# Loads of split query and key rows issued inside the projection stage of a four-layer network

### What is the reference?

```python
xm = xn * (1.0 + sc_a[:, None, :]) + sh_a[:, None, :]
qkv = (xm @ Wqkv).reshape(b, t, 3, H, hd).transpose(2, 0, 3, 1, 4)
q, k, v = (qkv[0], qkv[1], qkv[2])
scores = jnp.einsum('bhqd,bhkd->bhqk', q, k) * scale
scores = jnp.where(causal, scores, -jnp.inf)
attn = jax.nn.softmax(scores, axis=-1)
out = jnp.einsum('bhqk,bhkd->bhqd', attn, v)
x = x + gt_a[:, None, :] * _attention(xm, Wqkv, Wproj, bproj)
```

### What does the change do?

The rows of ones (and of the causal step) are now issued at the beginning of the projection, in one transfer for all three slots. After the write of each group SyncE issues the loads that a table, EARLY, names for it: all of group 0 and of group 1 in eight quarters, each behind a wait for the write of its own group. Group 2, which loaded in steps 3 to 6 of the attention, loads in steps 0 to 3; the bias rows move to steps 1 and 3, and the wait for all writes to step 4. From step 7 on the loads are as before. TensorE's wait for the rows of ones has the new count.

```diff
--- before.py
+++ after.py
@@ -343,6 +343,8 @@
               ("4", xg, NG, 1), ("5", xadd, 2 * B, GB)]
         LN_OF = {0: 0, 1: 2, 2: 4}
 
+        EARLY = [(), (0,), (1, 2), (3, 4), (5,), (6,), (7,), ()]
+
         V_PART = [(0, 2), (2, 1), (3, 1)]
         V_READY = [1, 1, 2, 3]
 
@@ -462,38 +464,34 @@
                         dst = tile[lo + at:lo + at + n * dh, r, :, :].rearrange("p g t -> p (g t)")
                         sp.dma_start(dst, src[skip[k] * dh:(skip[k] + n) * dh, :]).then_inc(tl[r], 16)
 
-                half = NG // 2
-                for s in range(half + G_MAIN):
-                    write_parts(Step(NG, s))
-
-
-                sp.wait_ge(wrq[0], WR_BASE[l.n] + 16 * l.halves * half // 2)
-                sp.wait_ge(wrk[0], WR_BASE[l.n] + 16 * l.halves * half // 2)
                 if l.n == 0:
                     sp.wait_ge(x0, B)
                 else:
                     sp.wait_ge(s2, S2_BASE[l.n])
                 for e in range(e_n):
                     lo = l.half * e + l.extra
-                    for r in range(3):
-                        sp.dma_start(TK[lo:lo + 2, r, :, :],
-                                     ones_b[:, :].unsqueeze(1).to_broadcast([2, 8, GT])).then_inc(ones_k, 16)
-                        if l.causal:
-                            for i, tile in enumerate((TQ, TK)):
-                                sp.dma_start(tile[lo - 1:lo, r, :, :],
-                                             step_rows[:, i, :].unsqueeze(1).to_broadcast([1, 8, GT]))\
-                                    .then_inc(ones_k, 16)
-                for s in range(half, NG):
-                    load_rows(0, 0, s - half)
-                    write_parts(Step(NG, s + G_MAIN))
-
-                for r in range(2):
-                    sp.wait_ge(wrq[r], WR_END[l.n])
-                    sp.wait_ge(wrk[r], WR_END[l.n])
+                    sp.dma_start(TK[lo:lo + 2, :, :, :].rearrange("p r g t -> p (r g) t"),
+                                 ones_b[:, :].unsqueeze(1).to_broadcast([2, 24, GT])).then_inc(ones_k, 16)
+                    if l.causal:
+                        for i, tile in enumerate((TQ, TK)):
+                            sp.dma_start(tile[lo - 1:lo, :, :, :].rearrange("p r g t -> p (r g) t"),
+                                         step_rows[:, i, :].unsqueeze(1).to_broadcast([1, 24, GT])).then_inc(ones_k, 16)
+
+
+                def written(g):
+
+                    for wr in (wrq, wrk):
+                        sp.wait_ge(wr[g % 2], WR_BASE[l.n] + 16 * l.halves * (g // 2 + 1))
+
+                for g in range(NG):
+                    write_parts(Step(NG, g + G_MAIN))
+                    for n in EARLY[g]:
+                        if n % GB == 0:
+                            written(n // GB)
+                        load_rows(n // GB, n // GB, n % GB)
+
                 if stop == "p1":
                     break
-
-                load_rows(1, 1, 0)
 
                 def load_gates(g, r):
 
@@ -508,8 +506,6 @@
                                  .partition_broadcast(128)).then_inc(bri[r], 16)
 
                 sp.wait_ge(vp, NG * (l.n + 1))
-                load_biases(0, 0)
-                load_biases(1, 1)
                 if l.gated:
                     sp.wait_ge(xt, NG * (LN_OF[l.n] + 1))
 
@@ -523,9 +519,20 @@
                             lo = l.half * e + l.extra
                             dst = TQ[lo:lo + 2, u // GB, :, S * (u % GB):S * (u % GB) + S]
                             sp.dma_start(dst, MT[16 * e:16 * e + 16, r, :]).then_inc(mrow[r], 16)
-                    if st.fixed is None or st.fixed + 1 < B - GB:
-
-                        if st.mod(-1, GB) == 0 and st.past(2 * GB - 1):
+                    if st.fixed is not None and st.fixed < GB:
+                        if st.fixed == 0:
+                            written(2)
+                        load_rows(2, 2, st.fixed)
+                    if st.fixed in (1, 3):
+                        load_biases(st.fixed // 2, st.fixed // 2)
+                    if st.fixed == 4:
+
+                        for r in range(2):
+                            sp.wait_ge(wrq[r], WR_END[l.n])
+                            sp.wait_ge(wrk[r], WR_END[l.n])
+                    if st.fixed is None or 2 * GB <= st.fixed + 1 < B - GB:
+
+                        if st.mod(-1, GB) == 0:
                             sp.wait_ge(s2, S2_BASE[l.n] + l.banks * GB * (st.div(-1, GB) - 1))
                         load_rows(st.div(-1, GB) + 1, st.mod(-1 - GB, 12) // GB, st.mod(-1, GB))
                     if l.gated and st.fixed in (0, GB):
@@ -1583,7 +1590,7 @@
                 if stop == "p1":
                     return
 
-                pe.wait_ge(ones_k, 16 * (18, 24, 27)[l.n])
+                pe.wait_ge(ones_k, 16 * (6, 8, 9)[l.n])
 
                 def mask_halves(first, later):
```

### What does the profiler show before the change?

How to read it: one execution, slowest core, us unless ns; L and a number is a source line. 1 busy time by engine, 2 the same in 40 slices (tenths; PEclk the granted TensorE clock), 3 DMA queues, 4 the chain that set the end, 5 groups by cost and what they waited for, 6 DMA issues and landing times.

```text
span 1014.9 us, 25468 instructions
## 1 busy us (share of the span) xinstructions
PE 786.9 (78%) x8620; PEld 566.7 (56%) x8620; DVE 653.7 (64%) x1786; ACT 528.4 (52%) x1139; POOL 423.2 (42%) x648
## 2 busy tenths in 40 slices
PE   4988989887428999987996428888866738888897
PEld 1566666674316777765774316656544426565565
DVE  3688888968436777746208547778768836675520
ACT  3434444426424666674546516667745826665453
POOL 6656666657531222224437601111134833334442
PEclk8889898987957999998998857999985969999799
DMA  6711111002486566511212774666100686671124
GB/s 156 212 37 47 47 46 46 2 1 68 111 209 106 108 115 119 92 26 55 71 42 70 205 138 83 105 112 108 35 2 0 195 227 143 155 168 56 46 70 117
DMA packets 61082, 95.06 MB, mean 94 GB/s; under 512 B 10270, under 2 KB 44590, under 8 KB 56366
## 3 DMA queue, kind: packets, MB, share of 16 engines
q1 hardware_dynamic: 60974, 93.63, 40.5%
HBM read 71.48 MB, written 21.12 MB: 91 GB/s over the span
## 4 chain that ended last, share of the span: by engine, by line
PE 32%; issue 17%; DMA 15%; DVE 12%; POOL 12%; SPq 7%; ACT 4%; DVEq 1%; POOLq 0%; ACTq 0%
DMA TKf<-parts_k_l 12%; DVE M L1296 5%; PE P L1776 5%; PE P L1768 4%; PE P L1617 4%; PE P L1696 4%; PE P L1642 2%; PE P L1595 2%; DVE XH L1257 2%; SPq L525 2%; POOL KBLK L652 2%; SPq L463 2%; DVE STATS L1245 2%; POOL TKf L640 2%; POOL Q3f L662 1%
## 5 line engine op out<-in xcount | busy, mean ns | idle before, releaser
L1296 DVE TENSOR_REDUCE M<-P 128x4 f32<-128x512 f32 x320 | 208.8, 686 | 116.8 <-PE P L1617 113.8
L963 ACT ACTIVATE PROB<-P 128x512 f32<-128x512 f32 x320 | 182.0, 593 | 65.4 <-PE P L1642 62.3
L751 POOL COPY HID<-VALL 128x144 f32<-128x144 f32 (+3 forms) x96 | 30.2, 317 | 339.8 <-PE P L1696 339.6
L1617 PE MATMUL P<-TKf,TQf 49*128 49x128 bf16 (+2 forms) x1280 | 82.6, 234 | 58.9 <-DMA TKf<-parts_k_l 35.5
L1617 PEld LDWEIGHTS P<-TKf,TQf 49*128 49x128 bf16 (+2 forms) x1280 | 57.0, 103 | 83.9 <-DVE M L1296 32.3
L909 ACT ACTIVATE XM<-P,V 128x128 f32<-128x128 f32 x192 | 76.4, 455 | 42.4 <-PE P L1551 42.3
L1696 PE MATMUL P<-PROB,HID 128*32 128x128 f32 x2560 | 93.7, 284 | 0.0
L1642 PE MATMUL P<-TQf,TKf 51*128 51x128 bf16 (+2 forms) x1280 | 78.9, 225 | 11.3 <-DMA TQf<-MT 8.8
L1776 PEld LDWEIGHTS P<-W,HID 128*128 128x128 f32 x512 | 65.7, 193 | 29.3 <-issue 17.8
L1551 PE MATMUL P<-ident,XH 128*128 128x128 f32 x192 | 37.6, 329 | 51.9 <-DVE XH L1257 51.9
L1028 ACT ACTIVATE HID<-P,C 128x512 f32<-128x512 f32 x64 | 44.0, 688 | 60.4 <-PE P L1768 60.4
(11 more groups left out here) (199 smaller groups left out, 1808.1 us busy)
## 6 DMA issues: line engine op xcount, KB each, us to landing
PROB<-gate_rows SPq DMA_DIRECT2D x32, 256.0 KB, 4.3
parts_q_l<-Q3f SPq DMA_DIRECT2D x32, 192.0 KB, 3.1
parts_k_l<-K3f SPq DMA_DIRECT2D x32, 192.0 KB, 3.3
TQf<-parts_q_l SPq DMA_DIRECT2D x32, 192.0 KB
TKf<-parts_k_l SPq DMA_DIRECT2D x32, 192.0 KB
XM<-gate_rows SPq DMA_DIRECT2D x24, 256.0 KB, 5.4
TQf<-parts_q_l SPq DMA_DIRECT2D x40, 128.0 KB
TKf<-parts_k_l SPq DMA_DIRECT2D x40, 128.0 KB
```

Source lines behind the costliest of these rows:

```text
L963: act.activation(PROB[:, r, l.first[j]:l.first[j] + 4, :].rearrange("p h q -> p (h q)"), bank(2 + j % 2), ACT.Exp).then_inc(ex, 1)
L1296: dve.tensor_reduce(M[:, r, l.first[j]:l.first[j] + 4], bank(j % 2).rearrange("p (h k) -> p h k", h=4), AX.X, ALU.max, negate=True).then_i ...
L1617: last = pe.matmul(bank(j % 2, 128 * i, 128 * i + 128), TQ[lo:lo + l.extra, r, h % 8, tok], TK[lo:lo + l.extra, r, h % 8, tok], start=not ...
```

### How long did it take before?

| what | value |
|---|---|
| median of 3 runs (lowest, highest) | 1025.02 us (1022.16, 1025.96) |
| the profiled execution's own time | 1016.64 us |
| its span in the trace | 1014.9 us |
| TensorE busy | 786.9 us (78%) |
| VectorE busy | 653.7 us (64%) |
| mean granted TensorE clock | 0.882 of full speed |
| DMA | 95.06 MB, mean 94 GB/s |

### What did the forecast say?

Bound by the hand-over from projection to attention, where TensorE idles for loads of split rows. Savings of 29, 4 and 2 us sum to 35, less 3 for delayed writes: 32 us, giving 993 us, range 979 to 1008.

### What happened to the run time?

The kernel now needs 3.5% less time.

The changed kernel takes 987.94 us (median; 984.01 to 993.23) against 1024.03 us of the kernel before: a ratio of 0.9651, with a 95% interval of 0.9598 to 0.9704. The two profiled executions took 1016.64 and 989.8 us by their own times, with spans of 1014.9 and 988.0 us. The forecast was 993 us with a range of 979 to 1008. From here on, a run over 1.5% above the fastest of its kernel on the same chip is counted as slow and left out.

The account below looks back on a forecast made before the run.

Parts of the forecast that it names:

- the three hand-overs from projection to attention: TensorE's idle time before the first score product: saves 14, 10 and 5 us in the three layers, together 29 us.
- 3 us for writes delayed by loads in the same queues: During the projection: a cost of 3 us, taken off the 35 us of savings, since loads share the writes' queues.
- The idle times that it left: Before each layer's first score product: 8, 4 and 3 us stay idle, for the last group's split, write slots and DMA.
- the rows of ones go where SyncE has time: Causal hand-over: SyncE's 13.0 us of issuing the rows of ones leaves the path to the first score product.
- later waits for loads: After attention's start: waits of 2.2 us (causal) and 3.1 (last); loading groups 1 and 2 sooner saves 4 us.
- a granted clock that rises sooner: At the attention's start: shorter idle time ends the stretch at clock 0.50 sooner, counted as 2 us.
- The rival: Projection: early loads saturate DMA, writes free slots late, 10 us lost a layer, about 1030 us; chance of slower 0.03.

### Why was the prediction right?

**The main cause.** The kernel became 3.5% faster (1024.03 to 987.94 us, ratio 0.9651 with an interval of 0.9598 to 0.9704; 0.9699 when it was measured once more on another chip), mainly because TensorE no longer waits for loads between each projection and its attention. That wait was 21.9, 14.2 and 7.5 us in the three layers. What is left is a wait of 4.9, 4.9 and 5.6 us for the last split of k into its bf16 parts, which itself waits for a write to free a slot of K3. From the start of the projection to the first score product the causal layer went from 57.3 to 43.9 us, and over the three layers, with what lies before the two later projections, 21.0 us were saved, 22.4 in a second pair of profiles. The attention stages became shorter by a further 7.9 and 9.5 us, as waits for loads inside them shrank too.

**Which part does it.** In the causal layer it is first of all the 18 issues of the rows of ones. They kept SyncE from issuing writes for 13 us, so Q3 and K3 came free late and the projection itself stood still. With only the rows of ones moved and merged, that stretch fell by 10.3 us (ratio of the whole kernel 0.9848). With only the loads moved it fell by 0.2 us, because the last split then waited 18.5 us for slots whose writes stood behind the burst. Both together give 13.4. In the second layer, with 6 such issues, the two parts give 3.5 and 2.9 us of 6.7. The traces show SyncE's issues one behind the other on the chain: with the rows of ones moved from before the first write to behind it, 7.5 us of issues, the second write left 4.5 us later and the first score product of the causal layer came 3.7 us later instead of earlier. The Trainium skill says in "DMA: Bandwidth & Descriptors", in its section on the anatomy of one DMA, that any wait for a semaphore happens on the issuing sequencer before dispatch. The trace agrees: in the changed kernel SyncE issued nothing from 270.9 us until the split of a group was done at 272.08, issued its write at 272.10, and issued the loads that follow in its program only behind it, at 274.70.

**The sum, term by term.** The prediction took 14, 10 and 5 us for the three hand-overs from projection to attention, 29 together, less 3 us for writes delayed by loads in the same queues. The profiles show 13.4, 6.7 and 0.9 in one pair and 13.9, 6.1 and 2.4 in the other. The idle times that it left, 8, 4 and 3 us, came out at 4.9, 4.9 and 5.6. The term that was mis-sized is the 3 us, for a cost of about 7. The idle time fell by 17.0, 9.3 and 1.9 us, but the stretches from the start of a projection to its first score product by 3.6, 2.6 and 1.0 less, 7.2 us in all (6.7 in the second pair): the projection itself became longer. Its writes share 0.92 of the DMA engines' time with 3.1 MB of loads. Their median time to landing rose only from 3.1 to 3.5 us (writes of Q3), but at the end of the projection, where the chain waits for them, they took 5.9 and 5.0. The prediction also held that the rows of ones go where SyncE has time. That is not so in the causal layer: their 7.4 us of issues are on the chain, and the first write left 12.1 us after the start of the projection instead of 8.8. In the last layer the wait for the split takes the place of the load's almost fully, so 0.9 and 2.4 us came for the 5 forecast. Loading group 1 inside the attention again gave back only 0.6, 1.0 and 3.5 us. So the loads of group 1 are a small part of the longer projection; how the rest divides between the writes, the loads of group 0 and SyncE's order is not shown.

**The attention.** The prediction took 4 us for later waits for loads and 2 us for a granted clock that rises sooner. The waits did go, and they explain the size: inside the three attention stages TensorE's waits for rows of TK fell by 7.2 us in one pair of profiles (18.7 to 11.5) and by 8.7 in the other (17.2 to 8.5), beside stages shorter by 7.9 and 9.5 us. Waits and stages are both short in all five profiles with group 1 loaded in the projection (4.8 to 11.5 us of waits; stages of 378.0 to 387.7 us) and long in the four without it (15.2 to 20.9; 391.3 to 403.9). The 4 us were too few because they counted only the first waits of the causal and the last layer; the rows read for the second layer ended at 590 us, ahead of its 5.4 us, which became 1.7.

The clock is the weaker term. In the causal layer it did not rise sooner. Two windows from the start of that attention, before and then after, with PEclk as the third number from the end:

```profile
292.00:302.00 10.00, 4.68 (x53) 3.05 (x55) 5.81 (x12) 0.27 (x1) 0.00 (x0) 0.50 0.82 158
302.00:312.00 10.00, 5.97 (x74) 4.00 (x70) 5.91 (x13) 2.58 (x6) 0.00 (x0) 0.50 0.69 115
```

```profile
281.00:291.00 10.00, 4.73 (x60) 3.06 (x55) 5.85 (x12) 0.34 (x2) 3.23 (x5) 0.50 0.94 236
291.00:301.00 10.00, 6.54 (x82) 4.53 (x80) 5.85 (x12) 2.58 (x6) 0.00 (x0) 0.50 0.57 120
```

With 21.9 or with 4.9 us of idle time ahead of it, this attention starts at 0.50, the lower of the two levels (1.2 of 2.4 GHz), for 20 us, with TensorE busy for about half of it, in turns with VectorE's maxima. The last layer is the same: 0.50 for 20 us, then 0.99 before and 0.97 after. In the second layer the third window of 10 us shows a difference in the first pair, before and then after:

```profile
608.00:618.00 10.00, 9.23 (x136) 6.83 (x138) 6.32 (x14) 5.22 (x11) 0.32 (x1) 0.50 0.37 75
```

```profile
587.00:597.00 10.00, 8.89 (x178) 6.28 (x171) 7.62 (x20) 7.01 (x16) 1.77 (x5) 0.90 0.09 18
```

In the second pair it is 0.71 and 0.74, so this is no firm gain. The Trainium skill describes in "TensorE: Matmul & The Clock Gate", in the section on HAM oscillation, how waits for DMA throttle the clock anew. The trace fits that (1.00 before the wait in both kernels, 0.50 behind it), but shows too that shortening such a wait from 21.9 to 4.9 us did not spare the lower level.

**The total.** The forecast was 32 us; the medians give 36.1 us and, on the second chip, 31.4, the profiled pairs 26.9 and 31.5 us by their spans. An overestimate of about 4 us at the hand-over after the allowance for delayed writes (21 to 22 for a forecast of 26) and an underestimate of 2 to 4 us in the attention largely cancel: the mechanism was right, and that the sum came out so near is in part luck. The 9 us between the first medians and the first profiles are not explained by the change: the profiled execution of the kernel before took 1016.64 us, less than each of its timed runs there (1022.16 and more), and on the other chips it took 1007.69 to 1024.71 us.

**The rival.** The strongest way to the other side was that the early loads saturate the DMA engines and slow each projection by 10 us. It was slowed by 3.6, 2.6 and 1.0 us, about a quarter of that size, and not by the loads alone. The bias rows, which the change moved into the attention's steps, showed no effect: with them put back ahead of the first step the kernel took 987.91 us beside 985.28, with overlapping intervals.

### What carries over to other kernels?

Where one engine issues both the writes that free a producer's buffers and the loads of the next stage, its issue order is a resource: count the issues between two writes, for 18 small ones cost 13 us and held up everything behind them. Load behind each group's own write instead of behind the last one, and move constant rows where the issuer has nothing to hold back; early loads alone gave 0.2 us at the causal hand-over, where the burst stood between the writes. Behind the first write is not such a place: there the same rows held back the second write, and the start came 3.7 us later. When a wait goes away, look for what ends the idle time next (here the write slots) and subtract it from the gain.

### What did the runs show of the hardware?

- Merging transfers saved less issue time than their number says: 18 issues took 13.0 us (0.61 to 0.79 us each), the 6 that move the same rows 7.4 us, since a single-row transfer of 24 x 1 KB into TK took 1.8 to 2.2 us to issue, where one of 8 x 1 KB took 0.61 to 0.74. The same shape into TQ took only 0.76 to 0.88 us; why they differ is open.
- The granted clock at the start of the causal attention stage stayed at 0.50 for 20 us whether TensorE had been idle for 21.9 us or for 4.9.
- The last attention stage took 98 us at a mean granted clock of 0.91 and 112 us at 0.82, in two kernels of which the second loads group 1 later. TensorE's busy time makes 8.2 of the 14 us (80.6 and 88.8), its waits for rows of TK 5.7 (1.2 and 6.9). Two profiles of the same kernel differ by up to 2.9 us in a stage, so a gain of some us inside one needs more than one profile.
